# A two-block transformer kernel on eight cores: the band of the windowed attention zeroed by GpSimd instead of masked on TensorE, with unread products between the steps

## The chip, the cores and the metric

The kernel runs on one Trainium2 chip, on all 8 of its NeuronCores. The cores work alone: none waits for another. Each core takes half of the query rows of one of four sequences in the second block, and computes the whole first block of its sequence. The metric is device time in microseconds (us) of one launch, which is that of the slowest core. Cores 0 to 3 are one die, cores 4 to 7 the other.

## The reference

The input is 4 sequences of 1024 tokens with 128 features, in fp32. The result is two blocks in a row, each `x + s * silu(f)`:

```
xn = layernorm(x)
s  = block 0: banded attention (16 heads of 8, window 128) + causal linear attention, projected,
     residual, then an MLP 128 -> 512 -> 128
f  = ternary feed-forward 128 -> 512 -> 128 with gelu and layernorm
x  = x + s * silu(f)
xn = layernorm(x)
s  = block 1: causal softmax attention, 16 heads of 64
f  = gated feed-forward 128 -> 352 -> 128 with FP4 quantised operands
x  = x + s * silu(f)
```

The change lies in the banded attention. Of each block of 128 queries (index r) against the block before and its own block of keys (index s, 0 to 255) it keeps a band:

```
scores = einsum(qb, kc) / sqrt(8)
band   = (s >= r + 1) & (s <= r + W)          # W = 128; first block: only s >= W as well
attn   = softmax(where(band, scores, -1e30))
out    = einsum(attn, vc)
```

## The kernel before

There is one instruction stream for each engine, written out by hand, and semaphores between them. Nothing is scheduled by a tool: what stands first in a stream is done first.

**Stages.** Layer norms and projections; the stacks (below); the banded attention, some 85 us of 520; the linear attention with the ternary feed-forward beside it; the MLP; then the causal attention of block 1 over 16 heads, with the FP4 work on GpSimd beside it.

**The stacks.** Queries and keys of the banded attention are split in a high and a low part (q_hi, q_lo, k_hi, k_lo), and DMAs of SyncE (L429) gather them into `qst` and `kst`, so that one product over 32 rows gives the full precision. They come in two chunks: the first 256 tokens (24 DMAs), then the other 768 (24 DMAs). `stack_in[0]` and `stack_in[1]` count them. TensorE waits for the first ahead of the first unit and for the second ahead of the scores of the third block.

**The banded attention** is cut into 32 units: 8 blocks of 128 queries, 4 units (of 4 heads) in each. For unit i:

- `unit_scores(i)` on TensorE: scores with queries on the partitions, into one of three PSUM pairs used in a ring.
- `unit_max(i)` on VectorE: the band's edge is copied over (COPY_PREDICATED, L1008), and the maximum of a row is taken (TENSOR_REDUCE, L1009). After each fourth unit `split_max` splits the maxima, TensorE transposes them (`transpose_max`, L1339) and ScalarE copies them to `negm` (L693).
- `unit_keys(i)` on TensorE, LAG = 7 units later: the scores again, with keys on the partitions, on top of the negated maximum. With `MASK_ON_PE` two more products of `ident_b` with `band_b` (128 x 512 bf16 each; half as wide in the first block) add -1e30 outside of the band.
- exp on ScalarE into `probs` (L684 for the first four units, L687 for the other 28), one of four buffers `pt`. It waits until `unit_values(i - 4)` has read that buffer.
- `unit_values(i)` on TensorE, two units after `unit_keys(i)`: probabilities times values into bank 6 or 7, columns 0 to 255. ScalarE copies a block's result out after each fourth unit (`evac_num`, L672).

Step k of TensorE's loop is: scores of unit k, keys of unit k - 7, the transposes if a block is due, values of unit k - 9. The first 7 steps, the fill, have scores alone.

**Products that nobody reads.** `turn(n, o)` on TensorE multiplies a 128 x 128 bf16 tile of ones, `spin`, with 256 columns, n times, into a place of PSUM that nothing reads. The kernel before has five calls of it ahead of the banded attention, the last with n = 32 right before the first scores.

**GpSimd** has nothing to do in the banded attention. It has masked the queries of the linear attention's first three blocks by then (`mask_queries`, L534, called from the loop over units) and waits for the linear attention.

## Time and profile before

| | us |
|---|---|
| median of 3 runs | 524.4 (523.64 to 525.34) |
| the profiled execution | 522.27 |
| its span, slowest core (core 6) | 520.4 |
| spans of the other cores | 499.5 to 512.1 |
| PE busy | 432.8 (83%) |
| DVE busy | 302.9 (58%) |
| ACT busy | 231.7 (45%) |
| POOL busy | 189.3 (36%) |

PE is TensorE, DVE VectorE, ACT ScalarE, POOL GpSimd, SP SyncE. The span runs from a core's first to its last instruction. The clock column (PEclk) is the TensorE clock granted in a slice, in tenths of full speed. A row of a timeline gives start and duration in us, engine, line of the kernel, operation, output <- inputs, shapes and the count of instructions merged in it; in brackets stands the time for which the engine had been idle and whom it waited for.

### The profile page before, as it was taken

The page shows a single profiled execution, that of the slowest core. Times are in us where ns is not written, and L with a number is a line of the kernel's source. Part 1 is how long each engine was busy: PE and PEld are TensorE (multiplying, and loading weights), DVE is VectorE, ACT ScalarE, POOL GpSimd, SP SyncE. Part 2 cuts the span into 40 slices and gives each one's busy share as a digit, 9 for nine tenths or more (in the row PEclk, how much of TensorE's full clock was granted, in tenths as well). Part 3 has the DMA queues.
Part 4 walks back from the last instruction along what each step waited for, and adds up shares of the span by engine and source line. Part 5 has one row for each costly group of instructions (what it writes and reads, how often), then busy time and mean ns, then how long its engine had stood idle before and what let it go on. Part 6 is the DMA issues. An engine that isn't in the chain of part 4 may idle for free.

```text
span 520.4 us, 7583 instructions; the slowest of 8 cores (499.5 to 520.4 us)
## 1 busy us (share of the span) xinstructions
PE 432.8 (83%) x3019; PEld 309.3 (59%) x3019; DVE 302.9 (58%) x519; ACT 231.7 (45%) x414; POOL 189.3 (36%) x124
## 2 busy tenths in 40 slices
PE   3797799999996744478882879998999899999986
PEld 2576566666671201037582558886877678777875
DVE  3373874355136666847835266665666666775653
ACT  0350132345433104016520346765778776655563
POOL 6691000000001100106985991395000895697000
PEclk9987555578888565668995699999999999999999
DMA  7014300000052000000000000000000000000000
GB/s 204 26 49 116 79 1 1 1 2 3 2 182 62 1 0 0 0 1 1 1 0 2 0 0 2 1 0 1 0 3 1 0 1 0 2 1 0 1 1 21
DMA packets 6130, 10.02 MB, mean 19 GB/s; under 512 B 1296, under 2 KB 4432, under 8 KB 5712
## 3 DMA queue, kind: packets, MB, share of 16 engines
q1 hardware_dynamic: 5520, 8.34, 5.9%
q10 hardware_dynamic: 576, 1.20, 0.8%
q8 instruction: 24, 0.39, 0.3%
q14 instruction: 10, 0.08, 0.1%
HBM read 6.13 MB, written 0.26 MB: 12 GB/s over the span
## 4 chain that ended last, share of the span: by engine, by line
PE 56%; DVE 18%; POOL 12%; ACT 7%; issue 5%; DMA 1%; POOLq 0%; DVEq 0%; ACTq 0%
PE pair L1224 48%; PE pair L1569 4%; POOL fp_w L599 3%; DVE probs L1063 2%; POOL fp_y L597 2%; DMA xs<-x 1%; ACT probs L758 1%; DVE red L1069 1%; POOL st L485 1%; DVE tmp L876 1%; PE pair L1339 1%; POOL fp_z L593 1%; ACT L758 1%; PE pair L1579 1%; POOL fp_z L591 1%
## 5 line engine op out<-in xcount | busy, mean ns | idle before, releaser
L1166 DVE TENSOR_TENSOR pt_lo<-pair,pt_hi 128x512 fp32r<-128x512 f32 x80 | 53.8, 689 | 41.1 <-ACT pt_hi L766 41.1
L766 ACT ACTIVATE pt_hi<-pair 128x512 fp32r<-128x512 f32 x80 | 46.1, 597 | 50.7 <-PE pair L1569 50.7
L1149 DVE TENSOR_REDUCE nm<-pair 128x1 f32<-128x1024 f32 (+1 forms) x64 | 52.3, 817 | 12.1 <-PE pair L1224 12.1
L758 ACT ACTIVATE probs<-pair,nm 128x1024 f32<-128x1024 f32 (+1 forms) x64 | 50.7, 793 | 8.5 <-DVE nm L1149 8.4
L1224 PE MATMUL pair<-pt_hi,vhl 128*128 128x256 f32 (+2 forms) x128 | 49.6, 404 | 2.6 <-DVE pt_lo L1166 2.6
L1224 PE MATMUL pair<-x_hi,y_hi 128*128 128x512 f32 x96 | 41.6, 433 | 9.9 <-DVE y_lo L1143 5.4
L687 ACT ACTIVATE probs<-pair 128x1024 f32<-128x1024 f32 x28 | 28.7, 1025 | 46.7 <-PE pair L1224 46.7
L534 POOL TENSOR_TENSOR x<-work,cst 128x512 f32<-128x512 f32 x3 | 3.1, 1040 | 125.6 <-PE pair L1224 125.6
L1569 PE MATMUL pair<-cst,probs 128*128 128x128 f32 x320 | 45.4, 272 | 0.9 <-DVE hh L1186 0.9
L599 POOL TENSOR_SCALAR fp_w<-fp_a 128x704 f32<-128x704 f32 (+2 forms) x20 | 43.2, 2162 | 1.8
L583 POOL TENSOR_TENSOR fp_a<-fp_a,qsc 128x704 f32<-128x704 f32 (+2 forms) x4 | 5.9, 1487 | 96.6 <-DVE qsc L900 55.0
L1224 PE MATMUL pair<-pt_lo,vhl 128*128 128x256 f32 (+2 forms) x128 | 40.6, 323 | 0.0
L1569 PEld LDWEIGHTS pair<-cst,probs 128*128 128x128 f32 x320 | 37.7, 140 | 2.2 <-issue 1.1
L1008 DVE COPY_PREDICATED pair<-cst,pair 128x512 f32<-128x512 int32 x28 | 19.4, 691 | 30.4 <-issue 30.3
L1224 PE MATMUL pair<-x_lo,y_hi 128*128 128x512 f32 x96 | 34.7, 361 | 0.0
L1224 PE MATMUL pair<-x_hi,y_lo 128*128 128x512 f32 x96 | 34.6, 361 | 0.0
L1224 PE MATMUL pair<-negm,ones_r 32*128 32x256 f32 (+1 forms) x128 | 29.6, 452 | 0.7 <-DVE wmax L1009 0.7
L1063 DVE TENSOR_TENSOR probs<-pair,cst 128x512 f32<-128x512 f32 x32 | 20.9, 673 | 15.5 <-PE pair L1224 15.5
L1224 PEld LDWEIGHTS pair<-pt_hi,vhl 128*128 128x128 f32 x128 | 24.4, 191 | 8.2 <-DVE pt_lo L1166 4.3
L1224 PE MATMUL pair<-qst,kst 32*128 32x128 f32 x240 | 27.9, 309 | 0.0
L1224 PEld LDWEIGHTS pair<-x_hi,y_hi 128*128 128x128 f32 x96 | 18.4, 191 | 15.5 <-ACT probs L758 5.3
L1224 PEld LDWEIGHTS pair<-qst,kst 32*128 32x128 f32 x240 | 27.4, 266 | 0.0
(268 smaller groups left out, 992.5 us busy)
## 6 DMA issues: line engine op xcount, KB each, us to landing
wts<-wtab SPq DMA_DIRECT2D x1, 1216.0 KB, 13.5
hw<-head_w SPq DMA_DIRECT2D x1, 1024.0 KB, 4.9
wo<-wo_t SPq DMA_DIRECT2D x2, 512.0 KB, 8.9
qst<-q_hi SPq DMA_DIRECT2D x8, 96.0 KB, 2.3
kst<-k_hi SPq DMA_DIRECT2D x8, 96.0 KB, 2.3
cst<-ctab ACTq DMA_DIRECT2D x1, 523.0 KB, 10.5
xs<-x SPq DMA_DIRECT2D x1, 512.0 KB, 7.4
wv<-wv_t SPq DMA_DIRECT2D x1, 512.0 KB, 6.0
```

What stands on the lines that cost most here:

```text
L583: flink(pool.tensor_tensor(b3(fa_), b3(fa_), scale(1), ALU.mult))
L597: flink(pool.tensor_tensor(fy_, fy_, fz1[:, 0:size], ALU.add))
L599: flink(pool.tensor_scalar((fz0 if n == 3 else fz1)[:, 0:size], fa_, op, None, ALU.is_gt))
L687: act.activation(p[:, :, :, :].rearrange("p a h q -> p (a h q)"), S.rearrange("p a h q -> p (a h q)"), ACT.Exp, scale=WIN_SCALE)\
L758: act.activation(pb[i % 2][:, P_AT[j]:P_AT[j] + WIDTH[j]], scores_of(j), ACT.Exp, bias=nm1[:, i % 2, j:j + 1], accum_out=dn1[:, i % 2, j:j ...
L766: act.activation(pt_hi[n % NPT][:, P:5 * P], t_bank(p, g), ACT.Copy).then_inc(t_hi, 1)
L1008: link(dve.copy_predicated(S[:, :, P:2 * P], bcm(cst[:, C_JGT:C_JGT + P].bitcast(I32), 4), before))
L1063: dve.tensor_tensor(am[s % 8][:, :, :], bank(s % 4).rearrange("p (j r) -> p j r", j=GH), bcm(cst[:, C_KLE:C_KLE + P], GH), ALU.mult).then_ ...
L1149: dve.tensor_reduce(nm1[:, i % 2, j:j + 1], scores_of(j), X, ALU.max, negate=True).then_inc(s_max, 1)
L1166: dve.tensor_tensor(pt_lo[n % NPT][:, P:5 * P], t_bank(p, g), pt_hi[n % NPT][:, P:5 * P], ALU.subtract).then_inc(t_lo, 1)
L1224: return pe.matmul(o, lhsT, rhs, start=start, stop=stop, **kw)
L1569: ins = pe.transpose(t_bank(p, g)[:, at:at + P], pb[p % 2][:, P_AT[j] + kb * P:P_AT[j] + (kb + 1) * P], ident)
```

## The change

1. `MASK_ON_PE` is now False. The two `band_b` products leave `unit_keys`. GpSimd, after each exp, sets what lies outside of the band to zero in place: one `affine_select` of 128 x 4 x 128 for each unit of the first block (L549 of the changed kernel), two for each of the other 28 units (L547 and L549). `unit_values` now waits for that (`win_cut`) instead of for the exp. `mask_queries` of blocks 0 to 2 now stand between these, ahead of units 12, 18 and 24.
2. The 24 DMAs of the first chunk of the stacks count on four semaphores, in the order of their issue (q_hi, k_hi, q_lo, k_lo), and `turn(32)` becomes five times `turn(10)`, with a wait for one of the four ahead of each of the last four.
3. Each of the 7 steps of the fill ends with `turn(6)`; each of the next 4 steps with `turn(3)` and each of the other 28 with `turn(1)`, these into columns 256 to 511 of the bank that the block's values go to.

```diff
-MASK_ON_PE = True
+MASK_ON_PE = False
...
-        stack_in = [sem("stack_in0"), sem("stack_in1")]
+        first_in = [sem(f"first_{name}_in") for name in ("q_hi", "k_hi", "q_lo", "k_lo")]
+        stack_in = sem("stack_in")
...
-                        .then_inc(stack_in[chunk], 16)
+                        .then_inc(landed, 16)
...
-                stack(qst, q_hi, 0, chunk)
+                stack(qst, q_hi, 0, chunk, stack_in if chunk else first_in[0])
...
                 drained(pe, b, "kv")
-                turn(32, bank(6)[:, 0:2 * P])
+                turn(10, bank(6)[:, 0:2 * P])
+                for arrived, n in zip(first_in, (8, 8, 4, 4)):
+                    pe.wait_ge(arrived, 16 * n)
+                    turn(10, bank(6)[:, 0:2 * P])
                 pe.wait_ge(set_a, 3)
...
-                    if i == 0:
-                        pe.wait_ge(stack_in[0], 16 * 24)
                     if n == 2 and i % 4 == 0:
-                        pe.wait_ge(stack_in[1], 16 * 24)
+                        pe.wait_ge(stack_in, 16 * 24)
...
                     if 0 <= k - LAG - 2 < NU:
                         unit_values(k - LAG - 2)
+                    if k < LAG:
+                        turn(6, bank(6)[:, 0:2 * P])
+                    elif k < NU + LAG:
+                        turn(1 if k >= LAG + 4 else 3, bank(6 + (k - LAG) // 4 % 2)[:, 2 * P:4 * P], start=False)
```

What `MASK_ON_PE = False` lets GpSimd do stood in the code before, behind the flag:

```
pool.wait_ge(*win_exp(b, i + 1))
p = pt[i % 4]
if i >= 4:
    pool.affine_select(p[:, :, 0, :], p[:, :, 0, :], pattern=[[0, 4], [-1, P]], base=-1,
                       channel_multiplier=1, compare_op=ALU.is_ge, fill=zero_reg)
pool.affine_select(p[:, :, 1, :], p[:, :, 1, :], pattern=[[0, 4], [1, P]], base=0,
                   channel_multiplier=-1, compare_op=ALU.is_ge, fill=zero_reg)\
    .then_inc(win_cut.sem, 1)
```

TensorE's stream, one unit of a later block before (`negm` is the copied maximum, `band_b` the band, `probs` the probabilities, `linT` here the values):

```order
L1224 MATMUL pair<-kst,qst 128x256 [waits max_in]
L1224 MATMUL pair<-kst,qst 128x256 x3
L1224 MATMUL pair<-negm_54,ones_r 128x256 [waits max_in,win_max]
...
L1224 MATMUL pair<-qst,kst 128x128 x2
L1224 MATMUL pair<-band_b,ident_b 128x512 x2
L1224 MATMUL pair<-probs,linT 32x128 [waits win_exp]
L1224 MATMUL pair<-probs,linT 32x128 x7
```

And the same unit now, between the unread product of the step before (`spin`) and its own:

```order
L1226 MATMUL pair<-spin 128x256
L1226 MATMUL pair<-kst,qst 128x256 [waits max_in]
L1226 MATMUL pair<-kst,qst 128x256 x3
L1226 MATMUL pair<-negm_54,ones_r 128x256 [waits max_in,win_max]
...
L1226 MATMUL pair<-qst,kst 128x128 x2
L1226 MATMUL pair<-probs,linT 32x128 [waits win_cut]
L1226 MATMUL pair<-probs,linT 32x128 x7
L1226 MATMUL pair<-spin 128x256
```

The two products with the band are gone, one narrow product is added, and the values wait for GpSimd's semaphore.

TensorE's stream ahead of the first scores and in the first steps of the fill, before:

```order
L1224 MATMUL pair<-spin 128x256 [waits drained_by_vector]
L1224 MATMUL pair<-spin 128x256 x31
L1224 MATMUL pair<-kst,qst 128x128 [waits stack_in0,drained_by_scalar,setup_a]
L1224 MATMUL pair<-kst,qst 128x128 x3
L1224 MATMUL pair<-kst,qst 128x128 [waits drained_by_vector]
L1224 MATMUL pair<-kst,qst 128x128 x3
```

And now:

```order
L1226 MATMUL pair<-spin 128x256 [waits drained_by_vector]
L1226 MATMUL pair<-spin 128x256 x9
L1226 MATMUL pair<-spin 128x256 [waits first_q_hi_in]
...
L1226 MATMUL pair<-spin 128x256 [waits first_k_lo_in]
L1226 MATMUL pair<-spin 128x256 x9
L1226 MATMUL pair<-kst,qst 128x128 [waits drained_by_scalar,setup_a]
L1226 MATMUL pair<-kst,qst 128x128 x3
L1226 MATMUL pair<-spin 128x256 x6
L1226 MATMUL pair<-kst,qst 128x128 [waits drained_by_vector]
```

Fifty unread products stand there instead of 32, and six more after each step's scores.

GpSimd's stream from the end of the projections on, before (`x`, `s` and `gate` are the buffers of the masked queries):

```order
L525 TENSOR_TENSOR xa<-xn,row 128x1024 [waits drained_by_scalar]
L534 TENSOR_TENSOR x<-work,cst 128x512 [waits features]
L534 TENSOR_TENSOR s<-work,cst 128x512
L534 TENSOR_TENSOR gate<-work,cst 128x512
L534 TENSOR_TENSOR x<-work,cst 128x512 [waits lin_a]
```

And now:

```order
L527 TENSOR_TENSOR xa<-xn,row 128x1024 [waits drained_by_scalar]
L549 AFFINE_SELECT probs<-probs 128x4x128 [waits win_exp] x4
L547 AFFINE_SELECT probs<-probs 128x4x128 [waits win_exp]
L549 AFFINE_SELECT probs<-probs 128x4x128
...
L549 AFFINE_SELECT probs<-probs 128x4x128
L536 TENSOR_TENSOR x<-work,cst 128x512 [waits features]
L547 AFFINE_SELECT probs<-probs 128x4x128 [waits win_exp]
```

Sixty selects are added in all (4, then 28 pairs), and three of the query masks move in between them.

## Rows read from the trace of the kernel before

**Rows 1.** The view of the cores: span and mean granted clock.

```profile
core 0: 499.5 us, clock 0.902
...
core 6: 520.4 us, clock 0.843
core 7: 512.1 us, clock 0.859
```

**Rows 2.** The page's 40 slices of 13 us, core 6.

```profile
PE   3797799999996744478882879998999899999986
...
PEclk9987555578888565668995699999999999999999
```

**Rows 3.** The chain that ended last, core 6, one block: start, us, what.

```profile
77.52 13.87 PE pair L1224 x128
```

**Rows 4.** Timeline of core 6, TensorE, one block at half clock.

```profile
76.45 1.06 PE L1339 MATMUL pair<-cst,probs 128*128 128x128 f32 x4
...
79.95 1.03 PE L1224 MATMUL pair<-band_b,ident_b 128*128 128x512 bf16 x2
80.91 1.08 PE L1224 MATMUL pair<-probs,work 128*32 128x128 f32 x16
...
91.17 1.06 PE L1339 MATMUL pair<-cst,probs 128*128 128x128 f32 x4
```

**Rows 5.** Timeline of core 0, one block at full clock.

```profile
95.88 0.60 PE L1339 MATMUL pair<-cst,probs 128*128 128x128 f32 x4
...
99.66 0.69 DVE L1008 COPY_PREDICATED pair<-cst,pair 128x512 f32<-128x512 int32 x1 [0.71 <-issue]
...
99.95 0.60 PE L1224 MATMUL pair<-band_b,ident_b 128*128 128x512 bf16 x2
100.38 0.69 DVE L1009 TENSOR_REDUCE wmax<-pair 128x4 f32<-128x512 f32 x1
...
100.49 0.64 PE L1224 MATMUL pair<-probs,linT 128*32 128x128 f32 x16
...
104.37 0.60 PE L1339 MATMUL pair<-cst,probs 128*128 128x128 f32 x4
```

**Rows 6.** Timeline of core 6, ScalarE: exp of unit 4, last copy of values.

```profile
70.62 1.03 ACT L687 ACTIVATE probs<-pair 128x1024 f32<-128x1024 f32 x1 [2.56 <-PE pair L1224]
...
149.43 0.38 ACT L672 ACTIVATE num<-pair 128x256 f32<-128x256 f32 x1 [0.85 <-PE pair L1224]
```

**Rows 7.** The same two instructions on core 7.

```profile
72.15 1.03 ACT L687 ACTIVATE probs<-pair 128x1024 f32<-128x1024 f32 x1 [2.56 <-PE pair L1224]
...
140.41 0.38 ACT L672 ACTIVATE num<-pair 128x256 f32<-128x256 f32 x1 [0.85 <-PE pair L1224]
```

**Rows 8.** GpSimd's groups of 128x512, core 6: count, busy us, mean ns.

```profile
L534 POOL TENSOR_TENSOR x<-work,cst 128x512 f32<-128x512 f32 x3 | 3.1, 1040 | 125.6 <-PE pair L1224 125.6
...
L499 POOL TENSOR_SCALAR linT<-wts,half 128x512 f32<-128x512 f32 x1 | 1.6, 1579 | 0.0
...
L501 POOL TENSOR_TENSOR wts<-sumT 128x512 f32<-128x512 f32 x1 | 1.3, 1270 | 0.1
...
L477 POOL MEMSET probs<- 128x512 f32 x1 | 0.5, 532 | 0.0
```

**Rows 9.** Timeline of core 6 ahead of the scores and in the fill.

```profile
38.60 2.50 SPq L429 DMA_DIRECT2D kst<-k_lo  x4
...
44.06 4.38 PE L1224 MATMUL pair<-spin 128*128 128x256 bf16 x32 [1.18 <-DVE tmp L977]
...
51.72 0.80 PE L1224 MATMUL pair<-kst,qst 32*128 32x256 f32 x4 [0.66 <-DVE wmax L1009]
...
56.16 1.09 PE L1339 MATMUL pair<-cst,probs 128*128 128x128 f32 x4 [2.29 <-DVE probs L1022]
```

**Rows 10.** DMA issues from 36 to 62 us: KB each, median us to landing.

```profile
kst<-k_lo SPq DMA_DIRECT2D x4, 32.0 KB, 1.9
```

More of the change, by code:

```diff
@@ L424, in _, with stack @@
             sp.dma_start(wts[:, W_PA:W_N], wtab[:, W_PA:W_N]).then_inc(wts_in, 16)
-            def stack(dst, src, piece, chunk):
+            def stack(dst, src, piece, chunk, landed):
                 at = slice(2 * P * chunk, 2 * P if chunk == 0 else L)
@@ L435, in _ @@
                     sp.wait_ge(split_hi, 1)
-                stack(qst, q_hi, 0, chunk)
-                stack(qst, q_hi, 2, chunk)
+                stack(qst, q_hi, 0, chunk, stack_in if chunk else first_in[0])
+                stack(qst, q_hi, 2, chunk, stack_in if chunk else first_in[0])
                 if chunk == 0:
                     sp.wait_ge(split_hi, 2)
-                stack(kst, k_hi, 0, chunk)
-                stack(kst, k_hi, 1, chunk)
+                stack(kst, k_hi, 0, chunk, stack_in if chunk else first_in[1])
+                stack(kst, k_hi, 1, chunk, stack_in if chunk else first_in[1])
                 if chunk == 0:
                     drained(sp, 0, "qa")
-                stack(qst, q_lo, 1, chunk)
+                stack(qst, q_lo, 1, chunk, stack_in if chunk else first_in[2])
                 if chunk == 0:
                     drained(sp, 0, "ka")
-                stack(kst, k_lo, 2, chunk)
-            for chunk in range(2):
-                sp.wait_ge(stack_in[chunk], 16 * 24)
+                stack(kst, k_lo, 2, chunk, stack_in if chunk else first_in[3])
+            for arrived, n in zip(first_in, (8, 8, 4, 4)):
+                sp.wait_ge(arrived, 16 * n)
+            sp.wait_ge(stack_in, 16 * 24)
             sp.wait_ge(*win_st(0, NU))
@@ L1299, in _ @@
                 drained(pe, b, "kv")
-                turn(32, bank(6)[:, 0:2 * P])
+                turn(10, bank(6)[:, 0:2 * P])
+                for arrived, n in zip(first_in, (8, 8, 4, 4)):
+                    pe.wait_ge(arrived, 16 * n)
+                    turn(10, bank(6)[:, 0:2 * P])
                 pe.wait_ge(set_a, 3)
```

## The prediction, made before the changed kernel had run

> **What bounds the kernel now.** I read the cores first. The slowest is core 6 with 520.4 us; core 7 has 512.1 and core 0 499.5, and the granted clock falls as the span grows: 0.843, 0.859, 0.902 [rows 1]. So the time is made by a stretch in which core 6 runs at a lower clock than core 0. The slices show where: PEclk of core 6 stands at 5 from the fifth to the eighth slice, from 52 to 104 us, while PE's busy digits there are mostly 9 [rows 2]. That is the banded attention. The chain of waits says the same: one block of four units is 13.87 us of TensorE's products with hardly a step of any other engine [rows 3]. GpSimd does not occur.
>
> What a unit costs at either clock is read from the transposes that come once in four units. On core 6 at a clock of 0.50 they are 91.17 - 76.45 = 14.72 us apart, 3.68 us a unit [rows 4]. On core 0 at 1.00 they are 104.37 - 95.88 = 8.49 us apart, 2.12 us a unit [rows 5]. VectorE needs 100.38 + 0.69 - 99.66 = 1.41 us a unit and had been idle for 0.71 [rows 5]: it is near, but not the bound.
>
> I take the stage from the start of unit 4's exp to the last copy of the values. It is 149.43 - 70.62 = 78.8 us on core 6 [rows 6] and 140.41 - 72.15 = 68.3 us on core 7 [rows 7]. After it core 6 needs 520.4 - 149.4 = 371.0 us and core 7 512.1 - 140.4 = 371.7 us, which the change doesn't touch.
>
> **The mask off TensorE.** The two band products hold TensorE from 79.95 to 80.91, 0.96 us a unit at half clock [rows 4], and from 99.95 to 100.49, 0.54 us at full clock [rows 5]. One unread product comes in: a row of 32 took 4.38 us, 0.137 each [rows 9], so between 0.11 at full clock and about 0.21 at half (the band products are twice as wide, 0.48 and 0.27 each). TensorE's unit becomes 2.12 - 0.54 + 0.11 = 1.69 us at full and 3.68 - 0.96 + 0.21 = 2.93 us at half clock.
>
> **The selects on GpSimd.** Each of the 28 later units gets two in-place selects of 128 x 512. The trace before shows no such operation, and this is the number on which all hangs. Bounds from the nearest rows: not under the MEMSET, which only writes as much, 0.53 us; up to the TENSOR_SCALAR, which also compares one input with a number, 1.58 us; between them TENSOR_TENSOR with 1.04 and 1.27 [rows 8]. The select reads one tensor and writes it back with an index instead of a second operand, so I take the cheaper TENSOR_TENSOR, 1.04: of the four rows it is nearest to the middle of the range (1.06). Per unit that is 2 x 1.04 + 0.04 for the start = 2.12 us. It is more than TensorE's 1.69 and VectorE's 1.41: GpSimd becomes the bound, at just the pace that TensorE now has at full clock. Behind the waiting values in TensorE's stream stand the next scores and keys, behind those VectorE's maximum and the next exp. But values stand two units after their keys and there are four `pt` buffers, so GpSimd finds its next exp done and stays fed.
>
> The stage is then 1.03 (exp) + 0.1 + 28 x 2.12 (59.4) + 3 x 1.04 for the query masks that now stand between (3.1) + 0.75 for the last values (16 products, 0.64 [rows 5]) and the hand-over = 64.4 us. That is 14.4 under core 6 and 3.9 under core 7.
>
> On GpSimd's pace for such work the trace shows 1.04 us beside VectorE's 0.69 for a select of the same shape, 1.5 times [rows 5, 8]. The Trainium skill (GPSIMD Engine Reference, Engine selection) says that GpSimd is about twice as slow as VectorE for elementwise work with two inputs and roughly at line rate with one. By "twice" the sum would come out on the other side; that is a rival below. By line rate a select would be near the MEMSET. The TENSOR_SCALAR with one input at 1.58 us disagrees with the second half of it.
>
> **The fill and the turns ahead of it.** The last DMA of the first chunk is issued by 38.60 + 2.50 = 41.1 us and lands 1.9 us later, at 43.0 [rows 9, 10], while TensorE comes to its unread products at 44.06 [rows 9]. All four arrivals are past: the waits cost nothing and hide nothing, and 18 more products stand on the path, 18 x 0.107 to 0.137 = 1.9 to 2.5 us. I take 2.2.
>
> In the fill TensorE waits 0.66 us for VectorE in a step and 2.29 us for the first maxima [rows 9]; VectorE takes some 1.35 us a unit. Six products are 0.64 us at full clock and go into these holes; at half clock they are 1.28 and, with the scores, over VectorE's step. In return the clock has no pause to fall in. From the first transposes at 56.16 to unit 4's exp at 70.62 are 14.5 us [rows 6, 9], partly TensorE at half clock; at full clock I estimate that 3.2 us of it go (transposes 0.5, unit 4's band 0.96, the rest from keys at half their time). The exp of unit 4 comes at -1.0 us. If the clock falls all the same: +2.2, +2.6 for two packs of six behind the transposes, -0.96, so +3.8.
>
> **Does the clock stay up?** On core 0 it is 1.00 all through the stage with TensorE never idle. Core 6 is at 0.50 with TensorE's rows just as gapless [rows 2, 3], so a full timeline alone does not raise it. Now TensorE would be occupied for 1.69 of 2.12 us, with pauses of some 0.4 us, and 0.43 us of wide products less. But the fill no longer has pauses of 2.3 us, and a core that came into the stage at full clock held it. I take full clock. At 0.81, core 6's other level, TensorE's unit is 2.09 us and still hidden.
>
> **Sum.** Core 6: 520.4 - 14.4 - 1.0 = 505.0. Core 7: 512.1 - 3.9 - 1.0 = 507.2, the slowest now. The span falls by 13.2, the profiled execution from 522.3 to 509.1. The median lies 2.1 above that execution: 511.
>
> **Rivals.**
> - *A cheap select* (0.8 us or less; the MEMSET speaks for it). Then TensorE and VectorE set the pace, some 1.7 us: stage 28 x 1.7 + 3 = 50.6, core 7 at 72.2 - 1.0 + 50.6 + 371.7 = 493.5, time 497.
> - *A dear select: GpSimd is the new bound and slower than what it relieves.* The place is TensorE's wait ahead of the values. At 1.58 us a pair is 3.2 us, the stage 89.6 + 5.0 = 94.6, core 7 at 537.5, time 541. It decides from where core 7 reaches 520.4: stage 77.5, pair 2.59, select 1.27. The TENSOR_SCALAR is above that, one TENSOR_TENSOR at it, one below. At twice VectorE's 0.69 a select is 1.38, the pair 2.80, the stage 83.4 and the time 530.
> - *The clock stays at or falls to half*: TensorE's 2.93 us bound, the stage 84, the exp 3.8 later, core 7 at 72.2 + 3.8 + 84 + 371.7 = 531.7, time 536. For it: less wide work, and half clock in front of a gapless TensorE. Against it: no pause over 0.5 us is left.
> - *Nothing moves*: select 1.25 to 1.3, gain and loss alike.
>
> **How the numbers follow.** Forecast (select 0.9 to 1.17, clock up) 0.38, its own range 503 to 519. Cheap select 0.20. Dear select 0.24. Half clock 0.12. Nothing moves 0.06. About 0.3% (1.6 us) is what a measurement of this kernel can tell from no change. Faster is 0.38 + 0.20 + 0.02 = 0.60, within 0.3% 0.05, slower 0.35. The range of 497 to 540 takes in the cheap select's 497 and all but the dearest; outside remain about 0.08 below and 0.10 above.
>
> **What would show it.** AFFINE_SELECT's mean near 1040 ns and GpSimd busy for almost all of the stage; TensorE waiting for it ahead of the values by about 0.4 us a unit; PEclk at 8 or more from 40 us to 145 us on every core; the spread of the cores down from 21 us to some 8, with core 6 no longer the last by far; first scores 2.2 us later after the unread products, none of which waits for an arrival. A mean above 1270 ns makes the forecast wrong, and so does a 5 in PEclk within the stage; a mean under 900 makes it too high.

## The result: slower, at half clock all through the band

The changed kernel takes 535.08 us (median of 4 runs, 533.95 to 536.23), the kernel before 524.02 us (520.04 to 525.34) beside it. The ratio is 1.0287 with a 95% interval of 1.0218 to 1.0356: slower. The forecast was 511 us, faster. The profiled execution took 535.75 us. Executions of one kernel differ by some per cent from launch to launch, as the cores of a die, or some of them, are granted a lower clock in some than in others: the ratios, and the third column of the table below, take only the undisturbed ones, and where no ratio stands these were too few for one.

The view of the cores of the changed kernel, span and mean granted clock:

```profile
core 0: 533.5 us, clock 0.817
...
core 6: 522.0 us, clock 0.846
```

All eight now stand at about the 0.843 of the slowest core of before or below it, and none is near the 0.902 of its core 0 [rows 1]. Before, every core got the clock back within the band, some early and some late. Now none does. The page of the changed kernel shows where (40 slices of 13.3 us, core 0):

```profile
PE   4789999999999745448892879998999899999986
...
POOL 6660035543440100105794992097000696598000
PEclk9987855555557785679997588999999999999999
```

The sixth to the twelfth slice stand at 5: the band up to its end at 160 us, while PE's digits are 9. GpSimd has 3 to 5 tenths there. It is not near full, though the forecast made it the bound. Its two groups of selects on the page (count, busy us, mean ns, idle time before them):

```profile
L549 POOL TENSOR_SCALAR_AFFINE_SELECT probs<-probs 128x512 f32<-128x512 f32 x32 | 21.3, 665 | 35.6 <-ACT probs L686 35.6
...
L547 POOL TENSOR_SCALAR_AFFINE_SELECT probs<-probs 128x512 f32<-128x512 f32 x28 | 19.6, 701 | 45.5 <-ACT probs L689 45.5
```

A select takes 0.67 to 0.70 us, not 1.04, and it waits for the exp far longer than it works. The chain of waits on core 0 is again TensorE alone, block after block (11.32 us of its products in one piece).

ScalarE's timeline of core 0 gives the places where the prediction cut the span: the exp of unit 4, two copies of maxima that are one block of four units apart, and the last copy of the values.

```profile
75.12 1.02 ACT L689 ACTIVATE probs<-pair 128x1024 f32<-128x1024 f32 x1 [2.24 <-PE pair L1226]
...
93.31 0.60 ACT L695 ACTIVATE negm<-pair 128x512 fp32r<-128x512 f32 x1
...
105.66 0.60 ACT L695 ACTIVATE negm<-pair 128x512 fp32r<-128x512 f32 x1
...
160.30 0.38 ACT L674 ACTIVATE num<-pair 128x256 f32<-128x256 f32 x1 [2.49 <-PE pair L1226]
```

Against core 6 of before, the slowest core of each kernel [rows 1, 6], the exp comes 75.1 - 70.6 = 4.5 us later, the stage is 160.3 - 75.1 = 85.2 us instead of 78.8 (+6.4), and what follows is 533.5 - 160.3 = 373.2 us instead of 371.0 (+2.2). Together that is the 13.1 us by which the span grew.

Busy times by stretch in the changed kernel, core 0. The columns are the stretch and its length, then PE, PEld, DVE, ACT and POOL busy with their instructions, the granted clock, DMA share and GB/s:

```profile
60.00:62.00 2.00, 1.37 (x12) 1.10 (x11) 1.93 (x6) 0.27 (x1) 0.00 (x0) 0.81 0.00 0
...
64.00:66.00 2.00, 1.55 (x19) 0.98 (x17) 1.97 (x6) 0.60 (x1) 0.64 (x1) 0.81 0.00 0
66.00:68.00 2.00, 1.87 (x19) 1.50 (x19) 1.93 (x7) 0.60 (x1) 0.40 (x1) 0.69 0.00 0
68.00:160.00 92.00, 91.93 (x984) 65.77 (x980) 38.31 (x88) 36.65 (x44) 41.52 (x62) 0.50 0.02 4
```

In the fill, with its packs of six unread products, the clock is up (0.81 here; 1.00 on core 6). It falls in the first steps that have keys, where the packs shrink to three. From 68 to 160 us it is at the lower level of 1.2 GHz, and TensorE is busy for 91.93 of 92 us. What sets the fall off is not shown: on core 0 TensorE misses 0.45 us and 0.13 us in the stretches of 64 to 68 us, less than the 0.63 us from 60 to 62 us, where the clock stayed, but on core 6 the fall follows at once on a stretch of 2 us in which it was busy for 1.07. What is shown is that nothing ends it: all eight cores stay at 0.50 from 68 us to the end of the band, with no pause.

The Trainium skill (TensorE: Matmul & The Clock Gate, "Why this matters for your kernels") advises to keep TensorE busy without a break to get and to hold the full clock. The 92 us at 0.50 with 0.07 us of pauses differ from that, and the measurement decides: what the profile calls busy is not yet what keeps the clock up.

### The profile page after: what moved, and what is told of

It reads as the page before. It is cut to its first block, busy times and chain, and to the rows that moved or that the text cites. A ratio compares the mean times of both kernels' runs of the same rounds, so it can differ in the third digit from the quotient of the medians.

```text
span 533.5 us, 7718 instructions; the slowest of 8 cores (522.0 to 533.5 us)
## 1 busy us (share of the span) xinstructions
PE 449.0 (84%) x3055; PEld 329.1 (62%) x3055; DVE 307.6 (58%) x519; ACT 232.8 (44%) x414; POOL 227.6 (43%) x184
## 4 chain that ended last, share of the span: by engine, by line
PE 61%; DVE 18%; ACT 8%; POOL 6%; issue 6%; DMA 1%; DVEq 0%; ACTq 0%; POOLq 0%
PE pair L1226 51%; PE pair L1576 5%; DVE probs L1065 2%; PE pair L1342 2%; ACT probs L760 1%; POOL fp_w L601 1%; DVE red L1071 1%; POOL st L487 1%; DVE tmp L878 1%; PE pair L1586 1%; ACT L760 1%; ACT pt_hi L768 1%; DMA xs<-x 1%; DVE probs L1047 1%; DVE pair L1010 1%
## 5 line engine op out<-in xcount | busy, mean ns | idle before, releaser
L1226 PE MATMUL pair<-spin 128*128 128x256 bf16 x228 | 42.3, 328 | 10.9 <-DMA xs<-x 5.8
L1226 PE MATMUL pair<-x_hi,y_hi 128*128 128x512 f32 x96 | 43.0, 448 | 9.9 <-DVE y_lo L1145 5.4
L1226 PEld LDWEIGHTS pair<-spin 128*128 128x128 bf16 x228 | 24.0, 111 | 28.6 <-issue 17.2
L547 POOL TENSOR_SCALAR_AFFINE_SELECT probs<-probs 128x512 f32<-128x512 f32 x28 | 19.6, 701 | 45.5 <-ACT probs L689 45.5
L549 POOL TENSOR_SCALAR_AFFINE_SELECT probs<-probs 128x512 f32<-128x512 f32 x32 | 21.3, 665 | 35.6 <-ACT probs L686 35.6
L1226 PE MATMUL pair<-x_hi,y_lo 128*128 128x512 f32 x96 | 35.9, 374 | 0.0
L1226 PE MATMUL pair<-x_lo,y_hi 128*128 128x512 f32 x96 | 35.8, 373 | 0.0
L1226 PE MATMUL pair<-negm,ones_r 32*128 32x256 f32 (+1 forms) x128 | 34.1, 526 | 0.6 <-DVE wmax L1011 0.6
L1226 PEld LDWEIGHTS pair<-qst,kst 32*128 32x128 f32 x240 | 33.1, 324 | 0.0
L1226 PE MATMUL pair<-qst,kst 32*128 32x128 f32 x240 | 32.2, 357 | 0.0
```

What stands on the lines that cost most here:

```text
L547: pool.affine_select(p[:, :, 0, :], p[:, :, 0, :], pattern=[[0, 4], [-1, P]], base=-1, channel_multiplier=1, compare_op=ALU.is_ge, fill=ze ...
L549: pool.affine_select(p[:, :, 1, :], p[:, :, 1, :], pattern=[[0, 4], [1, P]], base=0, channel_multiplier=-1, compare_op=ALU.is_ge, fill=zer ...
L1226: return pe.matmul(o, lhsT, rhs, start=start, stop=stop, **kw)
```

## The experiments

Each run of a group had the kernel before beside it on the same chip. Its medians were 520.2, 517.1, 519.9 and 519.6 us in the four groups (1 to 4, 5 to 8, 9 to 11, 12), of the undisturbed executions alone 517.2, 512.6, 521.6 and 519.6. Where cores differ, the table's last column gives the state of most of them. The block is the distance between two copies of maxima in the steady part, divided by four for a unit.

| | median us (runs) | undisturbed, median us (runs) | ratio to before [95%] | clock in the steady part of the band, unit us |
|---|---|---|---|---|
| changed kernel | 535.1 (4) | 535.8 (3) | 1.029 [1.022, 1.036] | 0.50, 3.09 |
| 1 band alone | 533.5 (5) | 526.0 (2) | 1.019 [0.998, 1.041] | 0.50, 2.76 |
| 2 turns alone | 529.7 (11) | 515.3 (3) | 0.999 [0.983, 1.016] | 1.00, 2.28 |
| 3 four unread in every unit | 526.1 (6) | 518.0 (1) | | 0.50, 1.00 from 80 to 110 us on, by core |
| 4 one pack of 48 | 520.0 (6) | 507.9 (1) | | 1.00 after the pack, 1.97 |
| 5 pack, none after | 504.9 (1) | 504.9 (1) | | 1.00 after the pack, 1.89 |
| 6 pack on 32 rows | 548.1 (2) | 542.2 (1) | | 0.50 |
| 7 more per unit, early | 531.2 (4) | 532.9 (2) | 1.040 [1.025, 1.054] | 1.00 or 0.81 to some 80 us, then 0.50 |
| 8 pack of 24, early | 532.5 (6) | 531.6 (5) | 1.037 [1.028, 1.046] | 1.00 or 0.81 to some 80 us, then 0.50 |
| 9 as 7, scan late | 523.6 (4) | 512.1 (1) | | 1.00 up to the last units (core 3: 0.50 from 64 to 84 us) |
| 10 as 9, 32 ahead | 510.3 (6) | 510.0 (3) | 0.973 [0.953, 0.994] | 1.00 or 0.81 up to the last units, on four cores to the end |
| 11 scan late, band on TensorE | 517.7 (6) | 514.2 (2) | 0.986 [0.972, 1.000] | 1.00, 2.28 |
| 12 as 10, scan early | 506.2 (6) | 496.6 (1) | | 1.00 or 0.81 to the end, 1.97 at 1.00 |

**Experiments 1 and 2: the parts apart.** The kernel before with the band on GpSimd alone, and the changed kernel with the band on TensorE.

```diff
 (1, in the kernel before)
-MASK_ON_PE = True
+MASK_ON_PE = False
 (2, in the changed kernel)
-MASK_ON_PE = False
+MASK_ON_PE = True
```

> Only the band goes to GpSimd; all unread products are as in the kernel before. Theory W (the band products were the wide work that raised the clock; without them the stage stays at 0.50 on all cores): unit = 3.09 us of the changed kernel less 0.32 for its unread product = 2.77 us, stage some 9 us shorter than in the changed kernel, 18 unread products less ahead of it (-2.4), fill again at half clock (+2): about 526 us. Rival P (GpSimd's selects are the trouble, through the wait ahead of the values): the same 535. Rival D (the unread products in the units disturb the clock): clock back at 1.00 from about 80 us as before, unit 1.6 to 1.7, about 500 us.

> Only the unread products and the four waits; the band stays on TensorE. Theory W: the fill is at 0.81 to 1.00 as in the changed kernel, the clock falls at the first units with keys or not at all, and the band products raise it again: PEclk of the stage at 0.8 to 1.0 for most of it, unit 2.2 to 2.3 us there; between 512 us (clock never falls: stage 28 x 2.3 = 64, all cores alike) and 530 us (it falls and comes back as late as before, plus 2.2 us ahead of the fill and 0.15 to 0.3 us a unit). Rival D (the unread products keep the clock down): 0.50 all through, unit 3.68 + 0.32 = 4.0, stage 112 us, about 555 us.

The page of experiment 1, which is of core 6, TensorE's granted clock in 40 slices:

```profile
PEclk9988555555567655759895679998999999999999
```

The busy times by stretch of experiment 1 on core 0:

```profile
76.00:145.00 69.00, 68.62 (x808) 53.48 (x808) 27.82 (x66) 30.92 (x36) 35.20 (x55) 0.50 0.01 2
```

And ScalarE's timeline of core 0, two copies of maxima one block apart:

```profile
97.59 0.60 ACT L693 ACTIVATE negm<-pair 128x512 fp32r<-128x512 f32 x1
...
108.64 0.60 ACT L693 ACTIVATE negm<-pair 128x512 fp32r<-128x512 f32 x1
```

The clock is 0.50 all through, without any unread product in the band. As in the kernel before it falls in the fill, and there the two differ by nothing: the band products come later. What differs is the return. In the kernel before all eight cores get it back inside the band, between 78 and 110 us; in experiment 1 all eight stay at 0.50 through 144 us, a few us ahead of the last copy of the values. So the turns are not needed to keep the clock down: two wide products less in a unit are enough. The block is 108.64 - 97.59 = 11.05 us, 2.76 a unit, just the working of the prediction without its unread product. The undisturbed executions of experiment 1 (523.3 and 528.7 us) are as expected, some 10 us under the changed kernel. Experiment 2 has the same turns as the changed kernel, and its clock is full. Busy times by stretch, core 3:

```profile
82.00:130.00 48.00, 48.00 (x729) 31.06 (x727) 21.42 (x52) 25.32 (x31) 0.00 (x0) 1.00 0.01 2
```

Its time is that of before (0.999) all the same, with executions from 512 to 552 us: what the early clock gives is taken again, partly by the 18 products more on the path; what makes the slow executions slow was not looked into. Core 3 never fell. On five of the eight cores (0, 1, 2, 4, 6) the clock does fall in the first steps with keys, between 56 and 64 us, much as in the changed kernel, and with the band on TensorE it is back at 1.00 by 64 to 72 us. Together the two say that the return of the clock hangs on the band's products, and the fall does not: it comes with the band on TensorE too.

**Experiments 3 to 6: what brings the clock back, and what holds it.** All in the changed kernel, the count of unread products in the steps with keys:

```diff
-    turn(1 if k >= LAG + 4 else 3, ...)
+    turn(4, ...)                                                                 (3)
+    turn(48 if k == LAG + 6 else 1 if k >= LAG + 4 else 3, ...)                   (4)
+    turn(48 if k == LAG + 6 else 0 if k > LAG + 6 else 1 if k >= LAG + 4 else 3, ...)   (5)
+    as 4, and the pack of 48 with spin[0:32] for both operands instead of spin[0:128]   (6)
```

> The changed kernel with four unread products in each unit instead of one (three in the first four), so as many columns of full width as the two band products had. Theory W: the clock comes back as in the kernel before, after a delay that differs by core; unit 3.09 + 3 x 0.21 = 3.7 us at 0.50 and about 2.0 at 1.00, so 515 to 528 us. Rival K (something else held it down, such as the wait for GpSimd): 0.50 all through, 535 + 28 x 0.64 = 553 us.

> The changed kernel with one pack of 48 unread products in step 13 (between units 4 to 6), and one a unit after it as in the changed kernel. It tells whether one a unit holds a clock that is once up. If it holds (theory W with memory): 0.81 to 1.00 after the pack, unit 1.69 us (2.1 at 0.81) for 25 units, 535 - 25 x 1.2 + 6 = about 510 us. If it doesn't: the clock falls back within a unit or two, unit 3.09, 535 + 6 to 8 = about 542 us.

> As the run with one pack of 48 in step 13, but with no unread product in the units after it. Theory H (the clock falls only in pauses or half-empty steps; a gapless stream of whatever width holds it): stays at 0.81 to 1.00 after the pack, unit 0.21 us less than with one a unit, block of four some 7.1 us at 1.00, 512 us. Rival N (the one product a unit is what holds it): 0.50 again within a block, block of four 11 us, 530 us.

> As the run with one pack of 48 in step 13, but the pack's products use 32 rows of the array instead of 128, with as many columns and as long in time. Theory R (what raises the clock is how many rows of the array work, not how long it is occupied): the clock stays at 0.50 in the pack and all through the stage, block of four 12.4 us, pack 10 us long: 543 us. Rival T (any gapless stretch of that length raises it): up as with the wide pack, some 516 us.

Experiment 3, busy times by stretch on core 3: half clock with four unread products in each unit, and full clock late, much as before. It fell in the expected 515 to 528 us.

```profile
85.00:95.00 10.00, 10.00 (x108) 6.87 (x100) 4.06 (x11) 3.24 (x4) 3.66 (x6) 0.50 0.01 2
...
105.00:140.00 35.00, 35.00 (x593) 25.97 (x591) 17.43 (x40) 20.18 (x25) 22.08 (x36) 1.00 0.01 2
```

Experiment 4, TensorE's timeline on core 0, the pack:

```profile
80.64 6.75 PE L1226 MATMUL pair<-spin 128*128 128x256 bf16 x48
```

And the busy times by stretch around it:

```profile
76.00:80.00 4.00, 4.00 (x41) 2.81 (x43) 3.89 (x7) 2.60 (x4) 2.82 (x3) 0.50 0.02 4
...
84.00:86.00 2.00, 2.00 (x21) 1.79 (x19) 0.00 (x0) 0.00 (x0) 0.00 (x0) 1.00 0.00 0
...
110.00:130.00 20.00, 20.00 (x350) 15.00 (x348) 11.00 (x24) 13.01 (x16) 14.21 (x23) 1.00 0.01 3
```

One pack of 48 raises the clock from 0.50 to 1.00 within itself (on cores 4 and 5 to 0.81), and it stays there to the end of the band on all eight; a unit is 7.88 / 4 = 1.97 us instead of 3.09. In experiment 5 nothing unread follows the pack, and the clock stays up still (busy times by stretch, core 0):

```profile
96.00:120.00 24.00, 23.31 (x428) 17.83 (x425) 19.82 (x45) 15.47 (x19) 17.87 (x29) 1.00 0.01 3
```

```profile
79.02 9.99 PE L1226 MATMUL pair<-spin 32*128 32x256 bf16 x46
```

And the busy times by stretch:

```profile
80.00:90.00 10.00, 10.00 (x61) 7.24 (x58) 0.61 (x3) 0.00 (x0) 1.02 (x1) 0.50 0.00 0
90.00:150.00 60.00, 60.00 (x661) 43.64 (x657) 26.28 (x63) 25.40 (x30) 26.91 (x43) 0.50 0.01 2
```

0.50 within the pack and for all that follows. Time on TensorE is the same or more, so the rows in use tell the two apart. That also fits the change: the band products ("128*128", each moving 512 columns of data) were the only ones of a unit's scores and keys that used the whole array; the rest there uses 32 rows. Rows alone are not enough, though: the products of a unit's values (16 in the timeline) are "128*32", all rows and a quarter of the array's columns. They stand in every unit of every version, and did not raise the clock in experiment 1. Wherever it came back within the band, the units or a pack held several products on the whole array; how rows and columns weigh against each other was not tried.

**Experiments 7 and 8: keep the clock up from the fill on.** The fill ends at full clock, so more unread products in the first steps with keys should carry it over.

```diff
-    turn(1 if k >= LAG + 4 else 3, ...)
+    turn(1 if k >= LAG + 8 else 3 if k >= LAG + 4 else 6, ...)     (7)
+    turn(24 if k == LAG + 4 else 1 if k > LAG + 4 else 6, ...)     (8)
 (8 only, ahead of the scores: 16 and four times 4 instead of five times 10)
```

> The changed kernel with six unread products instead of three in the first four steps that have keys, and three instead of one in the next four. Theory K (the clock is lost in just these steps, where the fill's six give way to three): it stays at 0.81 to 1.00 from the fill on, and with the select at 0.64 us the stage runs at TensorE's 1.7 to 2.1 us a unit: stage about 56 us, 535 - 30 = 505 us. Rival L (one wide product a unit is too little whenever): 0.50 from the first steps with one product on, block 12.4 us, 537 us.

> The changed kernel with six unread products in the first four steps with keys, one pack of 24 in the fifth, one a unit after it, and 32 instead of 50 unread products ahead of the first scores (16 and four times 4). Theory: full or 0.81 clock from the fill or at the latest from the pack (68 to 72 us) on; 18 products less ahead, 2.4 us; pack 2.6 us at full clock; stage some 53 to 58 us: about 502 us, faster than both kernels. If the pack of 24 is too short to raise a fallen clock: 0.50, about 537 us.

Both missed, by 26 and 30 us. The busy times by stretch of experiment 7 on core 0:

```profile
66.00:76.00 10.00, 9.84 (x132) 7.12 (x131) 8.65 (x23) 4.50 (x7) 3.94 (x7) 1.00 0.01 2
76.00:78.00 2.00, 1.57 (x23) 0.91 (x23) 1.98 (x1) 1.51 (x2) 2.00 (x1) 1.00 0.04 8
78.00:80.00 2.00, 0.51 (x12) 0.51 (x14) 1.95 (x4) 0.00 (x0) 1.58 (x3) 1.00 0.02 4
80.00:84.00 4.00, 3.79 (x55) 2.94 (x57) 3.27 (x7) 1.37 (x2) 1.23 (x2) 0.75 0.00 0
84.00:88.00 4.00, 4.00 (x50) 2.63 (x46) 1.66 (x5) 2.09 (x3) 1.65 (x3) 0.50 0.02 4
```

The clock passes the steps where it fell in the changed kernel, here and on five more cores, with a dip on some; on cores 2 and 7 it is at 0.50 by 72 us all the same. Then at 76 us something else stops TensorE. DVE and POOL show 1.98 and 2.00 us in one instruction each. The timeline names them:

```profile
75.24 2.73 DVE L996 TENSOR_TENSOR_SCAN work<-work 128x1024 f32<-128x1024 f32 x1
75.79 2.62 POOL L549 TENSOR_SCALAR_AFFINE_SELECT probs<-probs 128x512 f32<-128x512 f32 x1
...
79.49 0.38 PE L1226 MATMUL pair<-kst,qst 32*128 32x256 f32 x2 [1.92 <-DVE wmax L1011]
```

The scan belongs to the features of the linear attention and stands in VectorE's stream at unit 12. A select beside it takes 2.62 us and not 0.63, the scan 2.73 and not its 2.28 alone. The scan stands in front of VectorE's next maximum, TensorE waits 1.92 us for that, and behind the wait the clock goes to 0.50. In the kernel before the same scan stands at the same unit, but at half clock TensorE needs 3.68 us a unit and no select is in its way. Experiment 8 shows the same on core 0, with a wait of 2.15 us and 0.50 from 84 us on, though the scan takes only 2.27 us there.

Experiment 2 has no select, and its trace tells what the scan does alone. All eight cores are at 1.00 there; VectorE and TensorE on core 3:

```profile
70.32 2.29 DVE L996 TENSOR_TENSOR_SCAN work<-work 128x1024 f32<-128x1024 f32 x1
...
74.12 0.39 PE L1226 MATMUL pair<-kst,qst 32*128 32x256 f32 x2 [1.31 <-DVE wmax L1011]
```

TensorE waits 1.30 or 1.31 us on each core. So most of the stall is the scan's own place in VectorE's stream, not the meeting with the select; the longer waits have TensorE's shorter unit in them too, and how much the select adds was not taken apart. With the band on TensorE seven cores keep 1.00 behind that wait, and core 2 falls to 0.50 by 82 us and is back by 96. In experiment 7 five of the six cores that came to the scan at 1.00 or 0.81 lost the clock there, and none of them got it back in the band.

The Trainium skill (GPSIMD Engine Reference, Specifications) says that GpSimd shares its interfaces to SBUF with VectorE, and that they contend where VectorE reads two inputs from SBUF. The trace agrees: the scan names two, and the select beside it is stretched fourfold (2.62 us instead of 0.63).

**Experiments 9 to 11: take the scan out of the way.** The scan and the product behind it are moved behind VectorE's last unit (9, 10, 11); 10 also has 32 unread products ahead of the scores (16 and four times 4) instead of 50; 11 is the changed kernel's counts with the band on TensorE.

```diff
-                    if s == T + 4:
+                    if s == NU:
                         ... tensor_tensor_scan(z0[:, :], kf[:, :], kf[:, :], 0.0, ALU.add, ALU.bypass)
-                    if s == T + 5:
+                    if s == NU:
                         dve.tensor_tensor(z2[:, :], z0[:, :], qf[:, :], ALU.mult)
```

> The kernel with six unread products in the first four steps with keys and three in the next four, and VectorE's running sum (the scan) and the product behind it moved from the units 12 and 13 to behind the last unit's maximum. Theory S (the scan together with a select stops TensorE for 1.9 us, and in that pause the clock is lost): clock at 0.81 to 1.00 on all cores through the stage, blocks of four units 7.6 to 8.3 us, last copy of the values at some 130 us, about 502 us against 531 without the move. Rival L (one wide product a unit can't hold it): 0.50 again from about 85 us on, some 528 us.

> The same with 32 instead of 50 unread products ahead of the first scores (16 and four times 4). If the clock holds as well: 18 x 0.11 to 0.14 = 2.0 to 2.4 us less, about 500 us. If 50 were needed to enter the fill at full clock: at 0.50 in the fill, 4 us more at least, and maybe 0.50 in the stage.

> The unread products of the changed kernel and the four waits, the band on TensorE as in the kernel before, and the scan moved behind the last unit. Theory: full clock from the fill on on every core; TensorE's unit 2.28 us at 1.00 and 2.4 to 2.6 at 0.81, so blocks of 9.1 us: last copy of the values at about 133 us, some 508 us, slower than with the selects on GpSimd by 28 x 0.3 = 8 us.

All three came out slower than expected: 523.6 us in the median (512.1 undisturbed) against 502, 510.3 against 500, and 517.7 (514.2) against 508. The stall at unit 12 is gone and the clock is held: experiment 10 on core 2, busy times by stretch.

```profile
70.00:110.00 40.00, 40.00 (x679) 30.18 (x676) 30.94 (x73) 24.02 (x30) 25.75 (x41) 1.00 0.01 2
...
114.00:118.00 4.00, 2.72 (x46) 2.02 (x47) 3.37 (x2) 2.71 (x4) 4.00 (x3) 1.00 0.00 0
118.00:126.00 8.00, 8.00 (x91) 6.05 (x95) 0.00 (x0) 2.49 (x4) 4.68 (x8) 0.55 0.01 2
```

And its timeline there, VectorE, GpSimd and the values that TensorE has waiting:

```profile
113.13 2.77 DVE L996 TENSOR_TENSOR_SCAN work<-work 128x1024 f32<-128x1024 f32 x1
...
113.97 2.35 POOL L547 TENSOR_SCALAR_AFFINE_SELECT probs<-probs 128x512 f32<-128x512 f32 x1 [0.22 <-ACT probs L689]
...
117.95 0.65 PE L1226 MATMUL pair<-probs,work 128*32 128x128 f32 x16 [1.28 <-POOL probs L549]
```

At 0.9734 this version is faster than before, its interval (0.953 to 0.994) wholly below 1 but not by a full 2%. What is left is the meeting of scan and selects, moved: VectorE is done with its last unit while GpSimd still has selects, TensorE waits for these, and the 8 us behind run at 0.55. Cores 1, 2, 4 and 7 lose the clock so; cores 0, 3, 5 and 6 have the same two stretched selects and keep it. Experiment 11 has no select to collide with; it gains 1.4%, with an interval that just reaches 1 (0.972 to 1.000). Its unit at full clock is 2.28 us against 1.97. The band on GpSimd is thus worth about 0.3 us a unit, where the clock is held and the scan is out of its way. The times of 10 and 11 differ by more than the place of the band, as their unread products differ too.

**Experiment 12: the scan early.** As 10, but the scan and its product stand ahead of the first unit's maximum, where VectorE waits for TensorE anyway.

```diff
+                link(dve.tensor_tensor_scan(z0[:, :], kf[:, :], kf[:, :], 0.0, ALU.add, ALU.bypass))
+                dve.tensor_tensor(z2[:, :], z0[:, :], qf[:, :], ALU.mult).then_inc(feat.sem, 1)
                 for i in range(NU + 1):
...
-                    if s == NU:
-                        (both)
```

> The previous kernel (six, three, one unread products, 32 ahead of the first scores, selects on GpSimd) with the scan and the product behind it ahead of the first unit's maximum instead of behind the last one's. There VectorE waits 4.9 us for the scores and GpSimd has nothing to do, so the 2.28 + 1.22 = 3.5 us should cost nothing, and no select of 64 is left to be held up at 2.4 to 2.6 us. Theory S: full or 0.81 clock to the last unit on every core, the last two blocks 5.4 to 6.8 us as on core 0 of the previous run instead of up to 8.7, last copy of the values some 2 to 6 us earlier on most cores: about 505 us against 510. Rival: the clock is lost in the last eight units for another reason (they have no scores beside the keys): 510 us as before.

506.17 us (496.6 to 514.8, 6 runs) beside 519.63 (514.06 to 525.6, 11 runs): 0.974 of the medians, without an interval. Five of its six executions are below every one of the 11 of the kernel before, and its undisturbed one, 496.6 us, is the shortest of all versions. All eight cores hold their 1.00 or 0.81 to the end of the band. VectorE's timeline on core 4:

```profile
44.88 2.28 DVE L1046 TENSOR_TENSOR_SCAN work<-work 128x1024 f32<-128x1024 f32 x1
47.20 1.23 DVE L1047 TENSOR_TENSOR work<-work 128x1024 f32<-128x1024 f32 x1
49.11 0.70 DVE L1005 COPY_PREDICATED pair<-cst,neg 128x512 f32<-128x512 int32 x1 [0.69 <-issue]
```

The selects on its page, which is of core 6:

```profile
L549 POOL TENSOR_SCALAR_AFFINE_SELECT probs<-probs 128x512 f32<-128x512 f32 x32 | 20.3, 634 | 30.8 <-ACT probs L686 30.8
```

Both are done at 48.43 us and VectorE is idle for 0.69 us before its first unit begins; they cost nothing that shows, and a select is down to 0.634 us. The cores still differ, now by another level of the clock. Spans and clocks:

```profile
core 4: 491.3 us, clock 0.921
...
core 6: 512.7 us, clock 0.831
```

And the busy times of one stretch, core 4 and then core 6:

```profile
70.00:110.00 40.00, 40.00 (x690) 30.22 (x690) 30.94 (x71) 24.73 (x31) 27.50 (x45) 1.00 0.01 3
...
70.00:110.00 40.00, 40.00 (x627) 29.87 (x623) 27.20 (x67) 23.16 (x29) 24.47 (x39) 0.81 0.01 2
```

Core 6 has 0.81 of the clock for it and gets through 627 products instead of 690.

## Why the prediction was wrong, by its steps

**What bounds before: held.** TensorE at half clock in the band. The step units of the kernel at half and full clock, as read there, came out again: without the band 2.76 us (experiment 1) against a worked-out 2.93 - 0.21 = 2.72.

**Does the clock stay up: this step failed, and it decided the sign.** The prediction saw that a gapless TensorE can be at 0.50, and that 0.43 us of wide products leave each unit. It then took full clock because the pauses of the fill would be gone and because "a core that came into the stage at full clock held it". The second reason is a misreading. Unit 4's exp, where the stage begins, stands at 71.9 us on core 0 of the kernel before, and the busy times by stretch of that core show:

```profile
65.00:78.00 13.00, 13.00 (x110) 8.00 (x109) 9.21 (x20) 4.13 (x7) 0.00 (x0) 0.50 0.00 1
78.00:91.00 13.00, 13.00 (x204) 8.85 (x204) 8.94 (x19) 7.20 (x9) 0.00 (x0) 0.90 0.01 1
```

So it wasn't at 1.00 all through the stage, and no core of the kernel before came into it at full clock: all eight are at 0.50 from 64 to 76 us. What that trace shows is eight cores that got the clock back within the stage, with the band products in their units, and so it was no evidence for units without them. The first reason was about pauses. The clock stayed down for 92 us with no pauses at all, and the pauses of the fill did not even go: TensorE was busy for only 1.37 of 2 us at 60 us. In place of both the runs show that the band's products brought the clock back (all eight cores of the kernel before, and the five that fell in experiment 2; none in experiment 1), that a pack of products on the whole array does it as well (experiment 4) and the same pack on 32 rows does not (experiment 6). Once up, the units hold the clock without them (experiment 5), so the prediction was right that the clock can be held, and wrong that it would be up.

**The rival of half clock came true.** It had 0.12 and gave stage 84, exp +3.8 and 536 us; measured were 85.2, +4.5 and 535.08. Its mechanism in the stage was right: 84.99 to 85.2 us on every core. That its sum meets the time so closely is partly luck. It was made for core 7 with the fill at half clock, and the fill was not. On core 7 the exp came 2.2 us later (74.36 instead of 72.15) and not 3.8, and 367.9 us followed the band (527.4 - 159.5), not 371.7; on core 6 the exp even came 0.6 us earlier. The slowest core was another, core 0, with 75.1 and 373.2.

**The select was mis-sized.** 1.04 us was taken between bounds of 0.53 and 1.58; it is 0.634 where nothing disturbs it. GpSimd never was the bound, neither as the forecast had it nor as dear rival. The value of "cheap select" was right, but its time of 497 us was out of reach without the clock. Experiment 12, which has both, took 506 us in the median and 496.6 in its fastest execution.

**The unread product at half clock was mis-sized.** TensorE's timeline of the changed kernel, core 0, one of them and what follows:

```profile
124.58 0.39 PE L1226 MATMUL pair<-spin 128*128 128x256 bf16 x1
124.90 0.58 PE L1226 MATMUL pair<-kst,qst 32*128 32x256 f32 x2
```

It holds the stream for 124.90 - 124.58 = 0.32 us, not 0.21: alone between products with other weights it costs more than in a row of its kind. That is 0.11 of the 0.16 by which the unit came out above 2.93. The stage is only 1.2 us over its 84, though 28 units of 3.09 would be 86.5 already: the last units have no scores beside their keys, and the exps of the last blocks stand 2.8 us apart.

**TensorE's unit at full clock was mis-sized.** 1.69 us was worked out by taking both band products' 0.54 off 2.12. Experiment 4 has 1.97 with TensorE busy for 20.00 of 20 us, and with the band on TensorE (experiment 11) it is 2.28: the band products are worth 0.31 us at full clock, not 0.54 (both have one unread product in a unit). The 0.54 was read as the distance of two starts in one unit [rows 5], and that is not what the unit loses without them.

**The turns ahead: held.** The 50 products on core 0:

```profile
46.51 6.74 PE L1226 MATMUL pair<-spin 128*128 128x256 bf16 x50 [1.19 <-DVE tmp L979]
```

One row with no wait in it: none of the four arrivals binds, as predicted. Core 0 is at 0.81 there, as core 6 of before was with 4.38 us for its 32 [rows 9]: the added 18 cost 2.36 us. At 1.00 it is 5.63 us (core 6) less the 3.67 of core 0 of before, 1.96. The prediction had 1.9 to 2.5 and took 2.2.

**Not foreseen at all:** what the scan does to TensorE at full clock, and that it meets the selects. In the changed kernel a select takes 2.50 us beside the scan too, but that costs nothing that shows, for at half clock TensorE covers it. The scan decided experiment 8 and, on five cores, experiment 7. The prediction had listed what queues behind the waiting values, but not which instructions of VectorE would run beside a select. Its search for GpSimd's price took every row as if GpSimd were alone.

**What stays open.** Which measure of activity the clock goes by was not found: the runs tell rows from time, and raising from holding, but give no bound. What sets off the fall around the first steps with keys was not found either: behind the same fill it came on all eight cores of the changed kernel and on five of experiment 2. Experiment 3 (four unread products a unit, half clock until about 95 us on core 3) shows that having some products on the whole array is not enough at once. Core 3 of experiment 9 got the clock back at 84 us with six and three unread products in its units, where cores 2 and 7 of experiment 7 with the same counts did not. Why core 4 held its clock in experiment 7 (505.0 us beside 523.5 to 533.0) was not tried; core 5 was at 0.81 like it and waited 1.09 us where core 4 waited 1.10, and lost it. Nor was why a core is granted 0.81 for a whole execution. In experiment 12 it stands on neighbours together: cores 6 and 7 at 0.831 and 0.833 beside 4 and 5 at 0.921 and 0.922. The rest of 2.2 us behind the band of the changed kernel is put down to nothing shown.

## What to carry to other kernels

Ask of each product that is taken off TensorE whether it was the one that used the whole array: before a forecast leans on full clock, look at what clock each core enters the stretch with and in which units it changes, and for a stretch at full clock that lacks those products too; price the stage at half clock as the likely case where there is none. One pack of products on the whole array can buy the clock back (6.75 us here, for 1.1 us less in each later unit), and then the unit's own work may hold it; find that by the granted clock, not by the busy share. When work goes to GpSimd, list the long VectorE instructions that will run beside it; where TensorE waits for VectorE's next result behind one, move it into a stretch where VectorE waits anyway.

## What the runs showed of the hardware that was not expected

- The granted clock stays at 0.50 through 92 us of a TensorE that is busy for 91.93 us, with one product of 0.32 us on the whole array in a unit of 3.09, the others on 32 rows, or on 128 rows and 32 columns (a block's four transposes apart). A pack of 48 products over 128 rows raises it to 1.00; nearly the same pack over 32 rows, 9.99 us long, leaves it at 0.50.
- Raising and holding want different things: with the clock at 1.00 the same units without any unread product hold it (96 to 120 us of experiment 5), with it at 0.50 the same units with one each never raise it (changed kernel).
- An in-place select of 128 x 512 fp32 on GpSimd takes 0.634 us, less than half of the 1.58 us of a TENSOR_SCALAR of that shape [rows 8]. Beside VectorE's scan of 128 x 1024 it takes 2.05 to 2.72 us and ends some 0.4 us after the scan does. The scan keeps its 2.28 us on most cores; it takes 2.73 to 2.77 where a select started within 0.07 us of it and ran first (core 0 of experiment 7: select from 75.20 to 75.84, scan from 75.24 to 77.97).
- A wait of TensorE of 1.92 us at full clock was followed by half clock, while in the fill it kept 1.00 through stretches in which it was busy for 1.07 of 2 us (core 6 of the changed kernel). A wait of 1.28 us behind the stretched selects of experiment 10 was followed by 0.50 on cores 1, 2 and 4 and by 1.00 on cores 0, 3 and 5. A pause alone does not tell which way the clock goes.
